# Scores by query in pairs, and four steps of tanh, p and h in another order, in a fused attention and feed-forward layer

### Which function is being tuned?

```python
xn = layernorm(x)
qkv = xn @ Wqkv.T + bqkv                       # 16 heads of 16
scores = einsum('bhid,bhjd->bhij', q, k) / sqrt(16)
mask = (j <= i) & (j >= i - 63)
probs = softmax(where(mask, scores, -inf))
attn = (probs @ v) @ Wo.T + bo
ffn = (silu(xn @ wg.T) * (xn @ wu.T)) @ wd.T   # w = w_int / 127
out = x + attn + ffn
```

### What was edited?

The scores by query of slots k and k + 1 are both issued in the odd slot k, and the even slots have none (but for slot 0 of the first step). The transposed maxima go to the bank ps_t[0] in place of ps_s[1], and their transpose waits for an exp. ScalarE does tanh ahead of the high part of h in slots 1 and 7. VectorE does the low part of p of slot 6 in slot 6, between blocks 0 and 1 of the hidden layer, and block 2 ahead of the normalisation in slot 7 (it was behind it).

```diff
+        def slots_ahead(c, b, k):
+            ks = (k, k + 1) if k % 2 else (k,) if is_first(c) and k == 0 else ()
+            found = [slot_ahead(c, b, q) if q < TPC * NQ else slot_ahead(c + 1, 1 - b, 0) for q in ks]
+            return [f for f in found if f is not None]
-        max_cols_T = ps_s[1][:].bitcast(BF16)[0:SELR, 0:P]
+        max_cols_T = ps_t[0][:].bitcast(BF16)[0:SELR, 0:P]
...
             def transpose_max(t):
                 pe.wait_ge(s_nm, 4 * (t + 1))
+                wait(pe, s_exp, NQ * t - 1)
                 pe.transpose(max_cols_T, max_cols[:], identity_b[:]).then_inc(s_mT, 1)
...
# TensorE, step
-                    ahead = slot_ahead(c, b, k)
                     if u == 0:
                         pe.wait_ge(s_mrow, t + 1)
-                    if ahead is not None:
-                        if k == NQ - 1:
-                            pe.wait_ge(s_qaug, QA * (c + 2))
-                            pe.wait_ge(s_kaug, KA * (c + 2))
-                            if is_first(c - 1):
-                                pe.wait_ge(s_open, 16)
+                    if k == NQ - 1 and not is_last(c):
+                        pe.wait_ge(s_qaug, QA * (c + 2))
+                        pe.wait_ge(s_kaug, KA * (c + 2))
+                        if is_first(c - 1):
+                            pe.wait_ge(s_open, 16)
+                    for ahead in slots_ahead(c, b, k):
                         scores_by_query(*ahead)
...
# ScalarE, step
                     if u == NQ - 1 and not (is_last(c) and j == 1):
                         max_out(t + 1, 1 - j)
+                    if k in (1, 7) and not (k == 7 and is_last(c)):
+                        gate_tanh(c + k // 7, 4 if k == 1 else 2)
                     if k < 4:
                         h_high(c, b, k + 2)
...
-                    if k < 3:
+                    if k in (0, 2):
                         gate_tanh(c, k + 3)
-                    elif k >= 5 and not is_last(c):
+                    elif k in (5, 6) and not is_last(c):
                         gate_tanh(c + 1, k - 5)
...
# VectorE, step
                     if k > 0:
-                        p_low(TPC * c + (k - 1) // NQ, (k - 1) % NQ)
+                        if k != 7 or is_last(c):
+                            p_low(TPC * c + (k - 1) // NQ, (k - 1) % NQ)
...
                     elif k in (3, 7):
+                        if k == 7 and not is_last(c):
+                            hidden(c + 1, 2)
                         normalise_y(c, t, j, 0)
...
                     elif k >= 6 and not is_last(c):
                         if k == 6:
                             hidden(c + 1, 0)
-                        hidden(c + 1, k - 5)
+                            p_low(t, u)
+                            hidden(c + 1, 1)
```

### What does the profiler show before the change?

One profiled execution on the slowest core, in us unless ns is written; L12 is line 12 of the kernel. 1 busy time (PEld: TensorE's weight loads), 2 busy tenths in 40 slices (PEclk: granted clock), 3 DMA queues, 4 the chain that ended last, 5 costly groups with the idle time before them and its releaser, 6 DMA issues.

```text
span 472.6 us, 16951 instructions
## 1 busy us (share of the span) xinstructions
PE 444.9 (94%) x6305; PEld 412.3 (87%) x6305; DVE 372.7 (79%) x1667; ACT 329.4 (70%) x742; POOL 286.6 (61%) x434
## 2 busy tenths in 40 slices
PE   4899998999999999999999999999999999998986
PEld 3889897989898998989899898989999898988885
DVE  3657967697887979788787969788797979887975
ACT  4736876775769677676778777676877777675653
POOL 4754574565758657575857757576856757673520
PEclk9979998999999999999999999999999999999999
DMA  6792124152423325242432425241332425132001
GB/s 230 217 255 60 49 63 114 47 153 56 129 64 101 103 65 152 70 137 65 118 82 79 121 70 151 71 140 53 98 104 67 138 69 153 49 105 75 24 1 48
DMA packets 49363, 46.62 MB, mean 99 GB/s; under 512 B 4872, under 2 KB 48908, under 8 KB 49276
## 3 DMA queue, kind: packets, MB, share of 16 engines
q1 hardware_dynamic: 49280, 45.52, 34.4%
HBM read 8.54 MB, written 4.19 MB: 27 GB/s over the span
## 4 chain that ended last, share of the span: by engine, by line
PE 63%; DVE 19%; issue 8%; ACT 7%; DMA 1%; SPq 0%; ACTq 0%; DVEq 0%
PE ps_d L437 41%; PE ps_s L572 5%; PE ps_t L588 5%; DVE raw_i L1053 5%; PE ps_t L592 4%; DVE tanh_g L1068 3%; DVE y L1087 3%; DVE h_f L1072 2%; DVE stats L997 2%; ACT raw_i L876 2%; DVE p_lo L1062 2%; PE ps_y L611 2%; ACT tanh_g L888 1%; PE ps_y L612 1%; PE ps_y L613 1%
## 5 line engine op out<-in xcount | busy, mean ns | idle before, releaser
L437 PE MATMUL ps_d<-xT_hi,w_hi 128*128 128x256 f32 x512 | 143.0, 302 | 4.4 <-DVE h_f L1072 3.4
L1053 DVE CUSTOM_DVE_ANT_0 raw_i<-ps_s,mask_rows 128x128 bf16<-128x128 f32 x512 | 117.1, 284 | 26.7 <-PE ps_s L572 26.7
L437 PE MATMUL ps_d<-xT_lo,w_hi 128*128 128x256 f32 x512 | 133.4, 285 | 0.0
L876 ACT ACTIVATE raw_i<-ps_t 128x512 f32<-128x512 f32 x128 | 76.9, 601 | 60.8 <-PE ps_t L592 60.6
L437 PEld LDWEIGHTS ps_d<-xT_hi,w_hi 128*128 128x128 f32 x512 | 98.5, 192 | 8.6 <-DVE h_f L1072 6.8
L437 PEld LDWEIGHTS ps_d<-xT_lo,w_hi 128*128 128x128 f32 x512 | 98.9, 193 | 0.0
L1224 POOL TENSOR_TENSOR h_lo<-h_f,h_hi 128x256 fp32r<-128x256 f32 x96 | 76.1, 797 | 13.6 <-ACT h_hi L893 13.5
L882 ACT ACTIVATE p_hi<-raw_i 128x512 bf16<-128x512 f32 x128 | 80.8, 631 | 5.0 <-PE ps_y L613 1.1
L1062 DVE TENSOR_TENSOR p_lo<-raw_i,p_hi 128x512 bf16<-128x512 f32 x97 | 72.6, 749 | 6.7 <-ACT p_hi L882 6.5
L588 PE MATMUL ps_t<-max_rows,mask_sel 112*128 112x128 bf16 x512 | 75.1, 222 | 0.1
L592 PE MATMUL ps_t<-q_aug,k_aug 97*128 97x64 bf16 x1024 | 74.5, 192 | 0.0
(11 more groups left out here) (141 smaller groups left out, 1140.3 us busy)
## 6 DMA issues: line engine op xcount, KB each, us to landing
k_aug<-k_parts SPq DMA_DIRECT2D x96, 160.0 KB, 2.8
q_aug<-q_parts SPq DMA_DIRECT2D x96, 128.0 KB, 2.5
x_in<-in_L_attn_x SPq DMA_DIRECT2D x16, 256.0 KB, 2.7
out_rows_dram<-out_rows SPq DMA_DIRECT2D x15, 256.0 KB, 2.2
v_win<-v_win SPq DMA_DIRECT2D x16, 136.0 KB, 2.5
v_win<-v_win SPq DMA_DIRECT2D x32, 68.0 KB, 2.2
raw_i<-in_L_ffn_w_gate SPq DMA_DIRECT2D x1, 768.0 KB, 8.6
raw_i<-in_L_ffn_w_up SPq DMA_DIRECT2D x1, 768.0 KB, 11.2
```

Source lines behind the costliest of these rows:

```text
L437: mm = pe.matmul(dst, a, m, start=first and n == 0, stop=last and n == len(pairs) - 1, skip_group_check=True)
L876: act.activation(p_f[:, u % 2], ps_t[u % 2][:], ACT.Exp).then_inc(s_exp, 1)
L1053: ins = dve.tensor_tensor_reduce(masked[:, u % 2, i], ps_s[u % 2][:, i * P:(i + 1) * P], mask_rows[:], -1.0, -2.0 * NEG, ALU.add, ALU.min, ...
```

### How fast was the old version?

| | |
|---|---|
| time, median of 3 | 472.07 us (471.7 to 473.7) |
| the profiled execution | 474.45 us, span 472.6 us |
| TensorE (PE) busy | 444.9 us, 94% |
| its weight loads (PEld) | 412.3 us, 87% |
| VectorE (DVE) | 372.7 us, 79% |
| ScalarE (ACT) | 329.4 us, 70% |
| GpSimd (POOL) | 286.6 us, 61% |
| granted TensorE clock | 0.989 |
| chain that ended last, by engine | PE 63%, DVE 19%, issue 8%, ACT 7% |
| scores by query on PE, L572 | 1024 products, 53.5 us |
| maxima on DVE, L1053 | 512, 117.1 us; idle before them 26.7 us, for L572 |

### What was predicted before the run?

TensorE, busy 94% of the span, was taken as the bound. Of 1.3 us of work removed a step, 0.7 us at best would arrive; 0.6 us counted, times 15 steps, is 9 us, giving 463 us (range 458 to 468).

### Faster or slower?

Run time went down by 0.55%.

The changed kernel takes 468.65 us (median of 22 runs, 465.47 to 473.81), the kernel before 471.86 us in runs on the same chips. The ratio is 0.9945, with a 95% interval of 0.9925 to 0.9965: faster by about half a per cent, a third of the 9 us that were forecast. The profiled execution of the kernel before (474.45 us) and one of the 22 of the changed kernel (473.81 us) are slow ones, so their busy times and chains differ by more than the change.

What follows compares the result with a forecast made beforehand.

Steps and rivals of the forecast that it cites:

- Price of a block of scores by query: On TensorE: 0.45 us for a block, about 0.2 us for a second behind it; four pairs save about 1.0 us a step.
- Slots 1 and 2 give nothing, as TensorE waits there for VectorE: Ahead of hidden-layer block 5 TensorE already waits 0.48 us for VectorE's h, whose order is unchanged; no gain there.
- moving tanh ahead in slot 1: ScalarE's tanh moved ahead in slot 1: taken as worth nothing, since VectorE is busy then.
- From block 5 to slot 4, 0.2 us: From hidden-layer block 5 to slot 4, a pair and a removed block give 0.2 us a step.
- From the q projection to slot 0's scores by key, 0.5 us: ScalarE works without a gap until the row maxima come out; slot 0's scores by key can start about 0.5 us earlier.
- The wait of 0.40 us for the low part of p, ahead of the value products in slot 7: Slot 7 on TensorE: the earlier low part of p takes away the 0.40 us for which the value products wait.
- The slower case: Slot 3: a pair's second block waits 1 us for VectorE's maxima each step, giving 478 us; chance of slower 0.02.

Runs made afterwards that it cites:

- new order alone: Kernel before with only ScalarE's and VectorE's reordering (tanh, low part of p, block 2), scores by query in every slot as before; ratio 0.9989 (0.9955 to 1.0024).

### Why was the prediction wrong?

The direction was right and the size wrong: 463 us was forecast, with 458 to 468 as its range, and 468.65 us came.

**The main cause.** A step of 256 tokens has eight slots. The pairs save TensorE about 0.9 us a step, and it can use only 0.2 us of it, because TensorE sets the pace in only 10 of the step's 27 us. In the other stretch, from the q projection in slot 4 to block 5 in slot 2 of the next step, it waits for GpSimd's split of the row maxima, for ScalarE and for VectorE's list. That stretch took 16.78 us before and 16.88 us after, while TensorE's own stretch went from 10.02 to 9.81 us. The settled step fell by 0.12 us, from 26.81 to 26.69 us. The pairs alone turned their saving there into more waits for VectorE's h, with a step of 26.90 us and a ratio of 1.0051 (1.0018 to 1.0084). Taking away 0.50 us of VectorE's work in place, with the statistics of the layer norm over 16 of 256 columns, took 0.50 us from that stretch.

**Price of a block of scores by query: right.** I took 0.45 us for a block and 0.2 us for a second one behind it. Where a block went, the way from one slot's scores by key to the next slot's became 0.45 us shorter (slot 1 to 2, 2.26 to 1.81 us), and where a block became a pair 0.23 us longer (slot 4 to 5, 4.86 to 5.09 us). In the Trainium skill, TensorEngine Tiling (Array Packing), section Key Properties, says that a change of tiling mode drains TensorE. The trace agrees with it: the price lies at the two edges of a run of 64-column products. From the start of the last 128-column weight load to the first 64-column one 0.13 us pass, and 0.20 us from the last 64-column one to the next 128-column one, where loads inside the run follow each other at 0.03 us on average.

**Slots 1 and 2 give nothing, as TensorE waits there for VectorE: right.** VectorE's list from the value projection to block 4 took 4.1 us before and after, and the wait ahead of block 5 grew from 0.48 to 0.71 us. But moving tanh ahead in slot 1, which I took as worth nothing, seems needed to hold that: with the pairs and the whole old order the list took 4.2 us, with a wait of 0.12 us for the tanh of block 4. No run changed this step alone. Slot 0 was in no term of the sum: from its scores by key to VectorE's read of the value projection 3.45 us passed before and 3.54 after, which is the 0.10 us that the whole stretch grew by.

**From block 5 to slot 4, 0.2 us: right.** It is 0.21 us, all that is left of the pairs' saving once both halves of the change are in.

**From the q projection to slot 0's scores by key, 0.5 us: wrong, and it is nearly the whole miss.** This stretch took 9.17 us before (303.24 to 312.41) and 9.18 us after (299.40 to 308.58). I had read only that ScalarE was busy without a gap, and taken the rows of the maxima as coming no later than before; slot 0's scores by key could then follow them at once, 0.5 us earlier. But the rows came 0.44 us later. In us from ScalarE's first read of the q projection:

| kernel | start of the k projection's copy | start of the rows | slot 0's scores by key |
|---|---|---|---|
| before | 2.74 | 8.41 | 9.17 |
| pairs alone | 2.97 | 8.63 | 8.96 |
| new order alone | 2.74 | 8.61 | 9.28 |
| both | 2.97 | 8.85 | 9.18 |
| both, GpSimd's split of the maxima ahead of the low part of q | 2.97 | 8.64 | 8.95 |

The pairs put the rows off by 0.22 us and so had 0.21 us left to give; the new order put them off by another 0.22 us and took that back. It returned more in slot 0, which with the pairs alone took 4.64 us from its scores by key to slot 1's, and 4.02 us with both.

Two things stood against the rows. The pair in slot 5 stands ahead of the k projection, so ScalarE now waits 0.24 us for it:

```profile
302.37 0.84 ACT L855 ACTIVATE k_parts<-ps_d,bqk 128x256 bf16<-128x256 f32 x2 [0.24 <-PE ps_d L445]
...
306.88 0.59 ACT L884 ACTIVATE raw_i<-ps_t 128x512 f32<-128x512 f32 x1
...
308.25 0.28 ACT L906 ACTIVATE max_rows<-ps_t 112x128 bf16<-112x128 bf16 x1
```

And the rows need the transpose, which needs GpSimd. GpSimd gets to the maxima only after the rest of k and the low part of q. Before, its split ended at 311.05 and the transpose began at 311.13: no wait showed, and yet there was only 0.1 us of slack. After the change the split ended at 307.91 and the transpose began at 307.95. The wait for an exp that the change puts ahead of the transpose is not what held it, since that exp (L884 above) ended at 307.47. The chain of waits (start us, us, what) runs through it:

```profile
302.37 0.03 ACT k_parts L855
...
304.08 0.71 POOL qk_f L1219
304.79 0.43 issue
305.22 1.15 POOL q_parts L1223
306.37 0.64 POOL max_cols L1250
...
307.68 0.23 POOL max_cols L1256
307.91 0.04 issue
307.95 0.28 PE ps_t L589
...
308.43 0.39 ACT tanh_g L896
308.81 0.02 issue
308.83 0.43 DVE tanh_g L1078
```

Read it from the bottom: VectorE's block 2 waits for tanh, that for the rows of the maxima and these for the transpose, and the transpose waits for four operations of GpSimd behind 1.15 us of other work. With these four put ahead of the low part of q, the step fell from 26.69 to 26.46 us and the kernel to 0.9898 (0.9842 to 0.9953) of the time before. So this wait was real, and worth 0.23 us a step. The rest of the 0.5 us, the 0.23 us that the pair in slot 5 costs ScalarE, is in every kernel with that pair and in none without it.

**The wait of 0.40 us for the low part of p, ahead of the value products in slot 7: gone, but paid for.** The timelines of VectorE and GpSimd after the change show it at the new place:

```profile
305.22 1.15 POOL L1223 TENSOR_TENSOR q_parts<-qk_f,q_parts 128x512 bf16<-128x512 f32 x1
...
305.91 1.01 DVE L1072 TENSOR_TENSOR p_lo<-raw_i,p_hi 128x512 bf16<-128x512 f32 x1 [0.80 <-ACT p_hi L890]
306.34 0.67 POOL L1250 TENSOR_TENSOR max_cols<-neg_max,one 128x16 bf16<-128x16 f32 x1
307.08 0.22 POOL L1252 TENSOR_TENSOR neg_max_rest<-neg_max,max_cols 128x16 f32<-128x16 f32 x1
```

Each holds the other up. VectorE's low part of p takes 1.01 us in place of 0.69 and ends 0.55 us after GpSimd's 1.15 us operation does; GpSimd's next one takes 0.67 us in place of 0.22 and ends just after VectorE. In the kernel with the pairs alone, where the low part of p stayed in slot 7, the same first operation took 0.22 us. So the split maxima came 0.45 us later, about as much as the wait that had been removed. The Trainium skill, SBUF — State Buffer, section Who interferes with whom, says that a VectorE instruction with two inputs in SBUF contends with a GpSimd one that reads SBUF, and that the ports which the two share are locked exclusively. The trace agrees, with these four durations.

**The slower case:** a wait of a pair's second block for the maxima of the slot before. It didn't come in the changed kernel. It came, with 0.16 us, where the statistics had been put between block 4 and those maxima.

The error of method was to add up what TensorE saved and cap it with the one other engine that I had looked at. A third engine held the rows too, and the pair in slot 5 was left out of the sum, since I had ended that sum at slot 4.

### What carries over to other kernels?

An engine that is busy 94% of the time can still set the pace in less than half of a step. Find the loop that closes a step, cut it at the waits, and ask of each saving in which stretch it lies; a block moved is worth something only if it leaves the stretch that its own engine sets. The absence of a wait is not slack: before trusting it, take the distance between the end of what would release it and the start, here 0.1 us, and follow that producer's list as well. And two changes that bring nothing alone can bring something together, so a part that measures zero is not yet proved useless. Last, compare whole times at like granted clocks where the differences are as small as these.

### What did the runs show of the hardware?

Eight 64-column products between 128-column ones cost 0.45 us of TensorE's time, the next eight 0.23 us. VectorE and GpSimd operations with two inputs each in SBUF held each other up where they met, 1.01 us for 0.69 and 0.67 us for 0.22. The granted clock of an execution shows in its time: on one chip the kernel before took 468.3 us at 0.996 and at 1.0, and 471.9 to 472.2 us at 0.988 and 0.989. It was not expected how steady such a loop is: with no late copy a step repeats within 0.02 us, so a profile of one execution tells 0.1 us in a step apart, where the whole times of one kernel spread over 8 us.
